# From dense experts to top-2 experts by scattered rows, in a one-core attention and mixture-of-experts block

## The chip, the cores and the metric

One core of a Trainium2 chip runs the kernel. The metric is the time on the device of one launch, in microseconds (us), as the median of several runs. The names of the engines are those of the profile: PE is TensorE's matmul, PEld its weight load, DVE is VectorE, ACT is ScalarE, POOL is GpSimd, SP is SyncE, which here only starts DMAs.

## The reference, cut to what matters

```python
h = layernorm(x) * (1 + ca) + sa                  # x: (8, 256, 128); modulations from c
x = x + ga * attention(h)                         # 16 heads of 8, softmax over 256 keys
h = layernorm(x) * (1 + cb) + sb                  # xt: 2048 tokens of 128
logits = xt @ gate_w.T; scores = softmax(logits)  # 8 experts
idx = top_k(scores + gate_b, 2)[1]
weights = scores at idx
cw = sum(one_hot(idx, 8) * weights, axis=1)       # two of eight weights differ from 0
h1 = xt @ w1.T + b1; h3 = xt @ w3.T + b3          # for each expert, 256 columns each
a = swiglu(h1 * h3)        # g, l interleaved; min(g, 7) * sigmoid(1.702 g) * (clip(l, -7, 7) + 1)
routed = sum over e of cw[e] * (a[e] @ w2[e].T + b2[e])
shared = swiglu((xt @ sw1.T + sb1) * (xt @ sw3.T + sb3)) @ sw2.T + sb2
x = x + gb * (routed + shared)
```

Everything is float32. The matmuls that need the accuracy split an operand into a high and a low part in a reduced format (f32r), and one product is then three matmuls: high by high, low by high, high by low.

## The kernel before, in words

The 2,048 tokens are 16 tiles of 128, two tiles to a batch. Tokens stay in SBUF (`xs`) from the first load to the end.

**Attention** is a software pipeline. `body(b, par)` is called for b from -2 to 7 on every engine (`bodies`, L296 on); the four batches 2 to 5 run in a hardware loop of two passes, the others are written out. Each body has 16 slots. In a slot, PE computes scores of one head of the next batch so that DVE can take the row maxima (L1117, L762), scores of the present batch with the maximum already in the operand (L1131), of which ACT takes the exponential (L537), and the sums with the values (L1145). Around these lie, at slots that a table at the top of the file fixes, the projections of batch b+2, the transposes and the output projection of batch b-1, and the residual (L788, L793). POOL splits the staged projections of batch b+2 into the operands of the scores (`copy_group`, L422 and L425: four groups, five instructions each). SP moves four small rows of maxima per half batch (L363).

**The second norm and the gate** of the first 12 tiles lie in the last body, as wide operations over 12 tiles: moments (L842), square root by a table function on ACT (L556), normalisation (L858), transposes (L1208), modulation and split (L565, L567, L864), gate matmuls of 8 columns, exponential (L572), then the choice of two experts on DVE as a chain of operations on 96 columns (L885 to L912). The weights of the experts by token (`cw`) are transposed and go through a DRAM scratch, so that a broadcast can bring a row of them to all partitions.

**The experts** are dense: four chunks of 512 tokens, each with nine experts (the shared one is number 0). `first_layer` is 12 matmuls of 512 columns (L1062 to L1064) in two halves, `second_layer` one matmul pass of float32 (L1317) that adds into one bank over all nine. ACT evicts with the bias (L644, L653) and takes the sigmoid (L681); DVE multiplies and clips (L979, L982, L988, L991) and forms the product with (l + 1) (L1034); POOL multiplies by the token's expert weight (L453, from `cwB`, which SP loads by broadcast, 256 KB an expert, L385) and by the sigmoid (L462). The first chunk carries beside it what is left of the last batch and the norm and gate of the last four tiles. Chunks 1 to 3 are a hardware loop. ACT scales the result by the gate (L688), PE transposes it back (L1323), DVE adds the residual (L1040) and SP stores it.

The order within an engine is the order in which the code issues; engines meet at semaphores, each by its own name (`stage_ready`, `exp_done`, `x_ready`). No scheduler moves anything.

## Time and profile before

| what | value |
|---|---|
| median of the runs | 364.14 us (362.31 to 369.06) |
| profiled execution | 365.1 us |
| instructions | 6669 |
| busy: PE, DVE, ACT, POOL | 324.1, 289.1, 224.5, 191.0 us |
| attention, from the start to the first dense expert | 0 to 201.8 us |
| one steady batch | 19.45 us |
| one dense expert of 512 tokens | 3.63 us |
| bytes moved by DMA | 14.81 MB |

The profiled execution is within the runs' spread, so its rows can be summed against the median to within a microsecond. Busy times of the engines overlap. A row of the timeline has the start and the length in us, the engine, the line of the program, what it writes and reads, and at its end in brackets how long the engine stood idle before it and on whom it waited. The stages are told apart by the busy time in windows, where PEclk is the granted clock of TensorE as a share of full speed.

### The profile page before, as it was taken

Reading aid. Unit: us, or ns where it says so; the run is one execution under the profiler, and the core shown is the slowest. Engines: PE = TensorE matmul, PEld = TensorE weight load, DVE = VectorE, ACT = ScalarE, POOL = GpSimd, SP = SyncE. Lnnn points to the kernel's source line nnn. Section 1 sums busy time; section 2 is a strip of 40 time slices with the busy share of each in tenths; the row PEclk is TensorE's granted clock in tenths of the full one; section 3 lists DMA queues with packets and bytes.
Section 4 is the critical chain, followed back from the end, with each engine's and each line's share of the span. In section 5 each row is a group of like instructions: output and inputs, shape, how many; then the busy total and the mean of one; then the engine's idle time right before and its main releaser. Section 6 shows DMA issues by size and latency. Waiting matters only on the chain.

```text
span 365.1 us, 6669 instructions
## 1 busy us (share of the span) xinstructions
PE 324.1 (89%) x1948; PEld 238.8 (65%) x1948; DVE 289.1 (79%) x577; ACT 224.5 (62%) x413; POOL 191.0 (52%) x256
## 2 busy tenths in 40 slices
PE   2368898999999999999599998869999999999974
PEld 2355666777777786867387675646777777776741
DVE  2779767788888888887642689997899999998982
ACT  1444678787878778777794457562645545464441
POOL 2079927474645555578000044744557577666770
PEclk9978999999999999999885899996999999999995
DMA  6800000000000000000000051102112311121210
GB/s 194 322 7 0 4 3 4 4 2 5 4 2 4 2 2 2 1 4 3 4 0 0 7 115 53 55 17 79 35 57 86 85 52 64 59 85 57 77 38 30
DMA packets 8071, 14.81 MB, mean 41 GB/s; under 512 B 2008, under 2 KB 2400, under 8 KB 7920
## 3 DMA queue, kind: packets, MB, share of 16 engines
q1 hardware_dynamic: 8032, 14.51, 12.5%
q8 instruction: 11, 0.18, 0.2%
q14 instruction: 12, 0.10, 0.1%
q10 hardware_dynamic: 16, 0.02, 0.0%
HBM read 13.15 MB, written 1.11 MB: 39 GB/s over the span
## 4 chain that ended last, share of the span: by engine, by line
PE 72%; DVE 11%; ACT 6%; issue 5%; DMA 3%; POOL 1%; POOLq 1%; DVEq 0%; SPq 0%; ACTq 0%
PE bank L1062 12%; PE bank L1064 11%; PE bank L1063 11%; PE bank L1145 9%; PE bank L1117 7%; PE bank L1317 7%; PE bank L1131 7%; DVE M L762 3%; PE bank L1175 2%; DMA F<-in_wmod 1%; PE bank L1160 1%; DMA cwB<-cw_scratch 1%; DVE F L1034 1%; DVE st L799 1%; PE bank L1187 1%
## 5 line engine op out<-in xcount | busy, mean ns | idle before, releaser
L762 DVE TENSOR_REDUCE M<-bank 128x2 f32<-128x512 f32 x128 | 85.5, 683 | 16.0 <-PE bank L1117 15.4
L462 POOL TENSOR_TENSOR F<-F 128x512 f32<-128x512 f32 x35 | 45.6, 1303 | 91.4 <-DVE F L1034 91.4
L537 ACT ACTIVATE F<-bank 128x512 f32<-128x512 f32 x128 | 73.6, 600 | 12.3 <-PE bank L1131 10.8
L1062 PE MATMUL bank<-Kx,w13h 128*128 (+1 forms) x144 | 70.4, 489 | 0.5 <-DVE F L988 0.5
L1117 PE MATMUL bank<-Kx,Qst 128*128 128x512 f32 x128 | 58.8, 464 | 8.5 <-DVE M L762 5.9
L425 POOL TENSOR_SCALAR Kx<-stage,cols 128x256 fp32r<-128x256 f32 x128 | 60.2, 490 | 0.0
L644 ACT ACTIVATE F<-bank,b 128x512 f32<-128x512 f32 x36 | 24.8, 688 | 54.9 <-PE bank L1064 54.9
L1131 PE MATMUL bank<-Qst,Kx 128*128 128x256 f32 x256 | 53.6, 295 | 4.8 <-ACT F L537 4.8
L1064 PE MATMUL bank<-Kx,w13h 128*128 (+1 forms) x144 | 57.5, 400 | 0.0
L1063 PE MATMUL bank<-Kx,w13l 128*128 (+1 forms) x144 | 57.5, 399 | 0.0
L422 POOL TENSOR_TENSOR Qst<-stage,zcol 128x256 fp32r<-128x256 f32 x32 | 19.8, 620 | 70.7 <-DVE stage L752 58.6
L1131 PEld LDWEIGHTS bank<-Qst,Kx 128*128 128x128 f32 x256 | 48.3, 198 | 10.8 <-ACT F L537 5.5
L453 POOL TENSOR_TENSOR F<-F,cwB 128x512 f32<-128x512 f32 x32 | 46.6, 1456 | 1.2 <-DMA cwB<-cw_scratch 1.2
L1317 PE MATMUL bank<-F,w 128*128 128x512 f32 x72 | 39.9, 637 | 4.4 <-POOL F L462 3.5
L1062 PEld LDWEIGHTS bank<-Kx,w13h 128*128 128x128 f32 x144 | 27.8, 193 | 14.7 <-issue 8.3
L1145 PE MATMUL bank<-F,Vb 128*32 128x256 f32 x512 | 36.0, 401 | 1.0 <-ACT F L537 0.7
L1117 PEld LDWEIGHTS bank<-Kx,Qst 128*128 128x128 f32 x128 | 24.6, 193 | 18.1 <-DVE M L762 9.9
L1063 PEld LDWEIGHTS bank<-Kx,w13l 128*128 128x128 f32 x144 | 27.7, 193 | 12.2 <-issue 7.2
L520 ACT ACTIVATE hiS<-bank,cols 128x512 fp32r<-128x512 f32 x32 | 23.4, 733 | 16.6 <-PE bank L1064 14.8
L991 DVE TENSOR_SCALAR F<-F 128x512 f32<-128x512 f32 x36 | 32.4, 900 | 1.2
L979 DVE SCALAR_TENSOR_TENSOR F<-bank,b,F 128x512 f32<-128x512 f32 x36 | 26.7, 743 | 7.0 <-ACT F L644 6.9
L1064 PEld LDWEIGHTS bank<-Kx,w13h 128*128 128x128 f32 x144 | 27.6, 192 | 6.4
(139 smaller groups left out, 568.8 us busy)
## 6 DMA issues: line engine op xcount, KB each, us to landing
cwB<-cw_scratch SPq DMA_DIRECT2D x32, 256.0 KB, 3.2
F<-in_w SPq DMA_DIRECT2D x1, 2304.0 KB, 11.2
xs<-in_x SPq DMA_DIRECT2D x4, 256.0 KB, 4.8
Qst<-mhl SPq DMA_DIRECT2D x64, 4.0 KB
out_y<-ga_b SPq DMA_DIRECT2D x4, 256.0 KB
w<-in_w SPq DMA_DIRECT2D x1, 576.0 KB, 12.1
F<-in_wmod SPq DMA_DIRECT2D x1, 384.0 KB, 4.7
w<-in_w SPq DMA_DIRECT2D x1, 256.0 KB, 4.9
```

What stands on the lines that cost most here:

```text
L425: last = pool.tensor_scalar(Kx[:, par, J * g + j, :], stage[:, 1, g, :].bitcast(fp32), cols[:, 3 + j:4 + j], 0.0, ALU.mult, ALU.add)
L453: pool.tensor_tensor(X[r], pg[r], cwB[:, r, :], ALU.mult).then_inc(x_ready, 1)
L462: pool.tensor_tensor(av[r], X[r], sg[r], ALU.mult).then_inc(a_ready, 1)
L537: act.activation(pt[i % PE_RING], bank[ST_BANK + i % 2][:], ACT.Exp, scale=SCALE)\
L762: dve.tensor_reduce(out=M[:, par, i % 2, 2 * (i // 2):2 * (i // 2) + 2], in_=bank[S_BANK + i % 2][:].rearrange("p (a k) -> p a k", a=2), a ...
L1062: pe.matmul(out, hi, rhi, start=True, stop=False)
L1063: pe.matmul(out, lo, rhi, start=False, stop=False)
L1064: return pe.matmul(out, hi, rlo, start=False, stop=True)
L1117: pe.matmul(bank[S_BANK + i % 2][:], Qst[par][:, g, qt * P:(qt + 1) * P], Kx[:, par, 2 * pair:2 * pair + 2, :].rearrange("p a b -> p (a b) ...
L1131: last = pe.matmul(bank[ST_BANK + h % 2][:, k * S:(k + 1) * S], Kx[:, par, h, k * P:(k + 1) * P], Qst[par][:, h // J, :], start=True, stop ...
L1145: last = pe.matmul(bank[PV_BANK][32 * j:32 * j + 32, (g % 2) * S:(g % 2 + 1) * S], V[par][:, k, h, :], pt[h % PE_RING][:, k * S:(k + 1) * ...
L1317: last = pe.matmul(bank[Y_BANK][:], w2[:, n, :], av[n % R], start=False, stop=n == NX - 1)
```

## The change

`SC = NC - 1`: the first three chunks (batches 0 to 5, 12 tiles, 1,536 tokens) no longer pass through all eight experts. Only the fourth chunk (batches 6 and 7) stays dense.

- **Rows.** After the residual of a batch, its two tiles are normalised one token to a partition: moments, a start value and three Newton steps for the inverse root (`newton`, on POOL, for the last batches on DVE; ACT's square root table is not loaded for it), then `token_rows` writes 128 modulated floats to a token, ACT copies them for the second expert (`rows_copy`, slot 9), and the same rows are transposed for the gate and the shared expert. Beside each row stand two words: where its result goes, and its weight.
- **Destinations.** The routing runs in five groups of tiles (four tiles in bodies 4 and 5, four in body 6, then 2, 2 in body 7 and 4 at the end), and the rank of a token within its expert comes from matmuls with a triangular matrix of ones. A token goes to row rank of the expert's region in DRAM.
- **Scatter.** POOL writes the rows to these regions by 24 indirect DMAs of 128 rows of 520 bytes (`scatter`, L665): 8 at the start of body 6, the others after the last body. The regions are filled with zeros by one DMA of 7.7 MB that ACT starts in the first body.
- **Table.** DVE turns the counts into a table of 31 tiles (24 full ones and up to 7 for the remainders): first row and expert.
- **Tiles.** SP reads the first row of a tile from the table into a register and loads 128 rows. PE reads the expert's number into a register and addresses the weights by it. Tiles go in 16 pairs through transposes, four matmuls of 512 columns each (one of them the bias), evict, product, clip, sigmoid, transposes, second layer. ACT multiplies by the weight, and POOL scatters 128 rows of 512 bytes for each tile to `pair_rows` (`pair_out`, L698), at the row of the token's first or second choice.
- **Sum.** The shared expert of the three chunks runs before the tiles. During the last dense chunk PE adds, for each routed chunk, b2, the shared second layer and eight transposing matmuls of the two rows per token.
- **Loops.** Every hardware loop is written out.

```diff
-    cwd = nc.dram_tensor("cw_scratch", (NE, NT * P), fp32, kind="Internal").ap()
+    SC = NC - 1
+    ST = SC * CT
+    SB = SC * CW // S
+    CAP = ST * P
+    NTILE = 2 * ST + NE - 1
+    NPAIR = (NTILE + 1) // 2
+    ROW = D + 2
+    NROWS = (NE - 1) * CAP + NTILE * P
+    RT = 12
+    YR = 4
...
-            for b in range(-2, 2):
-                body(b, b % 2)
-            with e.Fori(0, (NB - 4) // 2) as i:
-                body(2 * i + 2, 0)
-                body(2 * i + 3, 1)
-            for b in range(NB - 2, NB):
+            for b in range(-2, NB):
                 body(b, b % 2)
...
+            for g in range(4):
+                sp.wait_ge(scat[g], scattered(g))
+            for i in range(NTILE):
+                first = sp.value_load(tab[0:1, i:i + 1], min_val=0, max_val=NROWS - P)
+                if i >= RT:
+                    sp.wait_ge(y_ready, (i - RT) // 2 + 1)
+                    sp.wait_ge(didx_ready, (i - RT) // 2 + 1)
+                sp.dma_start(hs[:, i % RT, :], slots_d[bass.ds(first, P), :]).then_inc(hs_in[i // 2 % (RT // 2)], DMA)
...
+            def destinations(c):
+                if c == 2:
+                    pool.wait_ge(scat[0], scattered(0))
+                pool.iota(h2row[c % 2][:, :, :, D].bitcast(mybir.dt.int32), pattern=[[P, CT], [CAP, 2]], base=c * CW,
+                          channel_multiplier=1).then_inc(iota_done, 1)
...
+                for t in range(n):
+                    for k in range(2):
+                        pool.indirect_dma_start(
+                            out=slots_d, out_offset=bass.IndirectOffsetOnAxis(ap=idx[:, g, k * n + t:k * n + t + 1], axis=0),
+                            in_=rows[:, (T.start + t) % CT, k, :], in_offset=None, bounds_check=NROWS - 1,
+                            oob_is_err=False).then_inc(scat[g], DMA)
...
             def body(b, par):
+                if b == 0:
+                    constants()
+                if 2 <= b < NB - 1:
+                    if b % 2 == 0:
+                        if b == 6:
+                            scatter(0)
+                        destinations((b - 2) // 2)
+                    newton(b - 2)
+                    token_rows(b - 2)
...
+            for q in range(NPAIR):
+                pair_out(q)
...
+            def rows_copy(r):
+                rows, t0 = batch_rows(r)
+                act.wait_ge(h2row_ready, r + 1)
+                if r == 4:
+                    act.wait_ge(scat[0], scattered(0))
...
+                    if b == -2 and i == 1:
+                        act.wait_ge(idle_zero, 5)
+                        act.dma_start(slots_d.rearrange("n w -> (n w)")[0:FILL_P * FILL_N * D]
...
+                for k, i in enumerate(pair_tiles(q)):
+                    e = chosen[i] = pe.value_load(tab[0:1, NTILE + i:NTILE + i + 1], min_val=1, max_val=NE)
...
+                    pe.matmul(out, ones[0:2, :], bias2[:, bass.ds(e, 1), :].rearrange("p a b -> p (a b)"), start=True, stop=False)
+                    pe.matmul(out, hi, wh, start=False, stop=False)
+                    pe.matmul(out, lo, wh, start=False, stop=False)
+                    last = pe.matmul(out, hi, wl, start=False, stop=True)
```

**POOL, at the start of body 6.** Before, after the splits for batch 7 (`Qst`, `Kx`) came the clearing of the buffer for the transposed weights and the last splits of the experts' weights:

```order
L422 TENSOR_TENSOR Qst<-stage,zcol 128x256 [waits st_mm]
L425 TENSOR_SCALAR Kx<-stage,cols 128x256 x4
L301 REGISTER_ALU
L301 COMPARE_AND_BRANCH
L437 MEMSET stage 128x2048 [waits copied]
L413 TENSOR_SCALAR w13h<-F 128x512 [waits w13_in]
L415 TENSOR_TENSOR w13l<-F,w13h 128x512 [waits w13hi]
L413 TENSOR_SCALAR w13h<-F 128x512 [waits w13_in]
L415 TENSOR_TENSOR w13l<-F,w13h 128x512 [waits w13hi]
```

Now the scatter of the first four tiles stands there (`slot_rows`), and behind it, waiting for it to land (`scat0`), the iota and the Newton steps of batch 4 (`rstd`, `std`):

```order
L589 TENSOR_TENSOR Qst<-stage,zcol 128x256 [waits st_mm,stage_ready]
L592 TENSOR_SCALAR Kx<-stage,cols 128x256 x4
L665 DMA slot_rows<-F,gaB 14746x130 [waits h2row_ready,rows_copied,w_ready,iota_done,idx_ready,filled]
L665 DMA slot_rows<-F,gaB 14746x130 x7
L619 IOTA F 128x8 [waits scat0]
L627 TENSOR_TENSOR r_6<-rstd 128x2 [waits rs_ready]
L629 TENSOR_TENSOR r_6<-r_6,std 128x2 [waits row_step]
L631 TENSOR_SCALAR r_6<-r_6 128x2 [waits row_step]
L633 TENSOR_TENSOR rstd<-rstd,r_6 128x2 [waits row_step]
```

They end in the rows of batch 4 (`F<-xs`), for which ACT waits:

```order
L633 TENSOR_TENSOR rstd<-rstd,r_6 128x2 [waits row_step]
L641 TENSOR_SCALAR F<-xs,mv,rstd 128x128 [waits cb_ready,row_step]
L641 TENSOR_SCALAR F<-xs,mv,rstd 128x128
L646 TENSOR_TENSOR F<-F,cwB 128x2x128 [waits row_step]
L649 TENSOR_TENSOR F<-F,cwB 128x2x128 [waits row_step]
```

The splits of the weights moved to earlier bodies, and this chain took their place.

**DVE, between the attention and the experts.** Before, the first chunk's products and clips ran here with the small steps of the last norm put between them:

```order
L988 SCALAR_TENSOR_TENSOR F<-bank,b,F 128x512 [waits t1l_ready]
L991 TENSOR_SCALAR F<-F 128x512 [waits pl_ready]
L979 SCALAR_TENSOR_TENSOR F<-bank,b,F 128x512 [waits sg_ready,t1g_ready]
L982 TENSOR_SCALAR F<-F 128x512 [waits pg_ready]
L1034 SCALAR_TENSOR_TENSOR F<-F 128x512 [waits x_ready,lc_ready]
L988 SCALAR_TENSOR_TENSOR F<-bank,b,F 128x512 [waits t1l_ready]
L991 TENSOR_SCALAR F<-F 128x512 [waits pl_ready]
```

Now the last two links of the Newton steps of the last four tiles and their normalisation (into `Vb`) stand ahead of the first low part of a tile of rows (`Kx<-bank,Kx`) and of everything of the pairs:

```order
L1236 TENSOR_TENSOR r_6<-rstd 128x2 [waits route]
L1238 TENSOR_TENSOR r_6<-r_6,std 128x2 [waits route]
L1240 TENSOR_SCALAR r_6<-r_6 128x2 [waits route]
L1242 TENSOR_TENSOR rstd<-rstd,r_6 128x2 [waits route]
L1271 TENSOR_SCALAR Vb<-xs,mv,rstd 128x128 [waits route]
L1271 TENSOR_SCALAR Vb<-xs,mv,rstd 128x128 x3
L1582 TENSOR_TENSOR Kx<-bank,Kx 128x256 [waits hTh_ready] x3
L1588 TENSOR_TENSOR gaB<-wrep,gaB 128x2 [waits hs_in0]
L1582 TENSOR_TENSOR Kx<-bank,Kx 128x256 [waits main_mm,hTh_ready]
L1597 TENSOR_TENSOR Vb<-bank,F 128x512 [waits h1_ready]
L1604 TENSOR_SCALAR Vb<-Vb 128x2x128 [waits p_ready]
L1605 TENSOR_SCALAR Vb<-Vb 128x2x128
```

So the small chain is no longer interleaved; the pairs stand behind the whole of it.

**PE, an expert against a pair.** Before, an expert's matmuls read weights at fixed places, and the only waits were for the evicts of earlier banks and for `a_ready`:

```order
L1062 MATMUL bank<-Kx,w13h 128x512 [waits pg_ready]
L1063 MATMUL bank<-Kx,w13l 128x512
L1064 MATMUL bank<-Kx,w13h 128x512
L1062 MATMUL bank<-Kx,w13h 128x512
L1063 MATMUL bank<-Kx,w13l 128x512
L1064 MATMUL bank<-Kx,w13h 128x512
L1316 REGISTER_ALU
L1317 MATMUL bank<-F,w 128x512 [waits a_ready]
L1062 MATMUL bank<-Kx,w13h 128x512 [waits pl_ready]
L1063 MATMUL bank<-Kx,w13l 128x512
L1064 MATMUL bank<-Kx,w13h 128x512
```

Now one pair has transposes of the rows (L2026) and of the gated product (L2059), and for each of its two tiles a load into a register (TENSOR_LOAD) and the matmuls at the address made from it:

```order
L2026 MATMUL bank<-ident,wrep 128x128 [waits hs_in5,hTl_ready]
L2026 MATMUL bank<-ident,wrep 128x128
L2059 MATMUL bank<-ident,hiS 128x128 [waits aT_ready,pa_ready]
L2059 MATMUL bank<-ident,hiS 128x128
L2040 TENSOR_LOAD gaB [waits p_ready,hTl_ready]
L2040 ISA x2
L2045 ISA
L2045 MATMUL bank<-Kx,rankc 128x512
L2046 ISA
L2046 MATMUL bank<-w13h,Kx 128x512
L2047 MATMUL bank<-w13h,Kx 128x512
L2048 REGISTER_ALU
```

A tile has 4 matmuls of 512 columns for 128 rows where an expert had 12 for 512 tokens, and between them stand instructions of PE's own queue.

## Rows read from the trace of the kernel before

**Rows 1.** The page: span, busy time, throughput of 40 slices, chain by engine.
```profile
span 365.1 us, 6669 instructions
PE 324.1 (89%) x1948; PEld 238.8 (65%) x1948; DVE 289.1 (79%) x577; ACT 224.5 (62%) x413; POOL 191.0 (52%) x256
...
GB/s 194 322 7 0 4 3 4 4 2 5 4 2 4 2 2 2 1 4 3 4 0 0 7 115 53 55 17 79 35 57 86 85 52 64 59 85 57 77 38 30
...
PE 72%; DVE 11%; ACT 6%; issue 5%; DMA 3%; POOL 1%; POOLq 1%; DVEq 0%; SPq 0%; ACTq 0%
```

**Rows 2.** Windows: stretch, us; busy (count) of PE, PEld, DVE, ACT, POOL; PEclk, DMA, GB/s.
```profile
105.80:125.25 19.45, 18.80 (x170) 14.60 (x164) 16.38 (x33) 15.75 (x33) 9.88 (x20) 1.00 0.01 3
157.30:173.90 16.60, 15.79 (x137) 11.53 (x137) 13.33 (x27) 11.44 (x24) 14.35 (x19) 1.00 0.01 3
173.90:201.80 27.90, 23.44 (x174) 18.25 (x176) 12.32 (x52) 19.01 (x38) 0.00 (x0) 0.74 0.01 2
190.00:202.00 12.00, 11.92 (x70) 9.38 (x73) 4.07 (x14) 5.24 (x12) 0.00 (x0) 0.52 0.00 1
...
280.00:314.00 34.00, 34.00 (x135) 24.47 (x133) 32.28 (x47) 18.14 (x30) 23.12 (x18) 1.00 0.22 71
```

**Rows 3.** Timeline of PE near the end; one row of the waits from 280 to 348.
```profile
336.62 1.02 PE L1317 MATMUL bank<-F,w 128*128 128x512 f32 x2
...
337.71 0.40 PE L1063 MATMUL bank<-Kx,w13l 128*128 x1
...
340.25 1.02 PE L1317 MATMUL bank<-F,w 128*128 128x512 f32 x2
...
350.90 0.39 PE L1064 MATMUL bank<-Kx,w13h 128*128 x1
...
PEld bank L1062 <- issue: 4.1, 17, 0.2
```

**Rows 4.** A copy of ACT (timeline) and the chain's step on L1253.
```profile
35.44 1.04 ACT L621 ACTIVATE gaB<-gt 128x1024 f32<-128x1024 f32 x1
...
37.61 1.80 PE bank L1253 x16
```

**Rows 5.** Lines of one steady batch: busy us, mean ns, idle before.
```profile
L425 POOL TENSOR_SCALAR Kx<-stage,cols 128x256 fp32r<-128x256 f32 x16 | 7.6, 490 | 0.0
...
L788 DVE TENSOR_TENSOR rt<-bank,ga_b 128x256 f32<-128x256 f32 x1 | 0.4, 415 | 0.0
L551 ACT ACTIVATE cch<-bank 128x256 fp32r<-128x256 f32 x1 | 0.4, 385 | 0.4 <-PE bank L1187 0.4
```

**Rows 6.** Timelines of POOL and ACT in the batch that starts at 157.3.
```profile
162.49 1.81 POOL L437 MEMSET stage<- 128x2048 f32 x1
...
167.73 0.37 ACT L502 ACTIVATE mhl<-bank 8x256 fp32r<-8x256 f32 x1 [0.72 <-PE bank L1160]
```

**Rows 7.** DMA issues with KB each and us to landing; one step of the chain.
```profile
cwB<-cw_scratch SPq DMA_DIRECT2D x32, 256.0 KB, 3.2
...
cT<-in_cT SPq DMA_DIRECT2D x1, 4.0 KB, 1.6
...
208.57 2.35 DMA cw_scratch<-stage
```

**Rows 8.** POOL's two-input pass (page), and two small operations of DVE (timeline).
```profile
L462 POOL TENSOR_TENSOR F<-F 128x512 f32<-128x512 f32 x35 | 45.6, 1303 | 91.4 <-DVE F L1034 91.4
...
240.13 0.19 DVE L906 TENSOR_REDUCE r<-cw 128x4 f32<-128x32 f32 x1
...
243.84 1.19 DVE L905 TENSOR_TENSOR cw<-xn,rev 128x32 f32<-128x32 f32 x1
```

**Rows 9.** Timeline of the last batch: table load, the wait behind it, routing.
```profile
178.02 1.28 ACT L537 ACT_TABLE_LOAD   x1
...
179.96 0.51 PE L1131 MATMUL bank<-Qst,Kx 128*128 128x256 f32 x2 [4.13 <-ACT F L537]
...
202.32 0.26 DVE L904 TENSOR_TENSOR xn<-xn,r 128x96 f32<-128x96 f32 x1
```

More of the change, by code:

```diff
@@ L401, in _ @@
+            for n in range(R + 1, NX):
+                expert_weights(n)
+            for c in range(NC):
+                store(c)
+            sp.wait_ge(dram_out, NC * DMA)
         @block.gpsimd
@@ L470, in _ @@
-            chunk(0)
-            with pool.Fori(1, NC) as c:
-                chunk(c)
+                pool.wait_ge(yx_ready, n + 1)
+                pool.wait_ge(sg_ready, n + 1)
+                if n >= R:
+                    pool.wait_ge(w2_mm, n - R + 1)
+                for slot in range(YR):
+                    pool.wait_ge(ysc[slot], DMA * pairs_in(slot))
+                pool.tensor_tensor(av[r], X[r], sg[r], ALU.mult).then_inc(a_ready, 1)
+            for n in range(NX):
+                if n > 0:
+                    gate(n - 1)
+                expert(n)
@@ new lines, in _, with slots_hT @@
+            pe.wait_ge(w2_in, DMA)
+            pe.wait_ge(small_in, 5 * DMA)
+            pe.wait_ge(table, 1)
+            def slots_hT(q):
+                if q == 0:
+                    pe.wait_ge(ot_ready, G * NB)
+                if q >= 1:
+                    pe.wait_ge(hTl_ready, q)
+                pe.wait_ge(hs_in[q % (RT // 2)], hs_loaded(q))
+                for k, i in enumerate(pair_tiles(q)):
+                    at = k * P
+                    last = pe.transpose(bank[HT_BANK][:, at:at + P], hs[:, i % RT, 0:D], ident[:])
+                last.then_inc(hT_mm, 1)
@@ new lines, in _ @@
+            slots_hT(0)
+            slots_hT(1)
+            for q in range(NPAIR + 2):
+                if q + 2 < NPAIR:
+                    slots_hT(q + 2)
+                if q >= 2:
+                    slots_aT(q - 2)
+                if q < NPAIR:
+                    slots_main(q)
+                if q >= 2:
+                    slots_y(q - 2)
+                if q == 3:
+                    normed2T()
+                if q == 6:
+                    gate(4)
+                if q in (7, 8, 9):
+                    cwT_chunk(q - 7)
+                if q == 13:
+                    cwT_chunk(SC)
```

1410 lines of the change are left out of this document (1028 added, 382 removed).

## The prediction, on record before the changed kernel ran

> **What bounds the kernel now.** The page comes first: TensorE (PE) is busy 89% of a span of 365.1 us and carries 72% of the chain of work that ended last [rows 1]. The runs have a median of 364.14 us; the profiled one is 1 us above it, and the sum below is made against the profiled one. Then the busy time by windows [rows 2], which shows four regimes. A steady attention batch takes 19.45 us, with PE busy for 18.80 and VectorE (DVE) for 16.38: PE bound, with DVE 3.1 us behind. The batch at 157.3 takes 16.6. The last one takes 27.9, from 173.9 to 201.8, and the granted clock is 0.74 in it. A stretch of 34 us in the dense experts has PE busy for all of it. So the reader should see that PE's work sets the time nearly everywhere, and that POOL is idle half the time: it is the engine that the change loads.
>
> **The dense experts.** An expert of 512 tokens is 12 first-layer matmuls of 512 columns at a pace of 0.23, (340.25 - 337.71) / 11, and one of float32 in the second layer (two passes): from one L1317 to the next is 340.25 - 336.62 = 3.63 us [rows 3]. The whole stage lies between 201.8 and 365.1, 163 us for 4 x 9 experts. The last first-layer matmul starts at 350.9 and ends near 351.3; from there to the end of the span is a tail of 13.8 us.
>
> **What the change takes and adds, part by part.**
>
> *Attention up to the last batch.* Before, it starts at 173.9.
> - Start: 6 more matmuls, ACT copies for the modulation rows and unrolled bodies; by 1.04 us for an ACT copy of 1024 columns and 1.8 us for the sixteen pieces of L1253 [rows 4], + 2.5 (between 1.0 and 4).
> - Batches 2 to 5: each has two transposes more (0.3), one ACT evict (0.38), one 256-column subtraction (0.42) and two aggregates with three linked tiny operations on DVE (0.2 each as in rows 8, about 1.1 in all) [rows 5, 8]. PE has 0.65 us free of 19.45, DVE 3.1 us, so I take 2.2 us a batch as exposed, 9 for four. Bounds: 0 (all of it in DVE's gap) and 3.5 a batch, with the 27 linked operations of routing at 0.22 in the same gap (6 in one or two batches).
> - The batch at 157.3 is the place that matters. POOL copies for batch 7 until L437 starts at 162.5, 5.2 us after the batch's start [rows 6]. Now 8 row scatters stand behind that, then an iota that waits for all eight to land, 12 linked operations of `newton` and 4 of `token_rows`; ACT copies those rows at slot 9, where L502 ran at 167.73, 10.4 us into the batch. What an indirect DMA costs POOL the trace does not show. Bounds: 0.49, POOL's cheapest pass over 128x256 [rows 5], and 3.2, the landing of a 256 KB broadcast [rows 7]. I take 1.3, the price of POOL's pass over two inputs [rows 8], since writing 128 row addresses is a loop over as many elements. Sum: 5.2 + 8 x 1.3 + 2.0 for the landing (between 1.6 for 4 KB and 2.35 for the scratch [rows 7]) + 0.2 + 12 x 0.2 + 1.9 = 22.1. That is 11.7 after ACT's slot 9, and ACT, which holds the exponentials behind it, stands still; + 12. By 0.49 it is + 5, by 3.2 it is + 27.
>
> The last batch then starts at 173.9 + 2.5 + 9 + 12 = 197.4.
>
> *The last batch.* Norm and gate of 12 tiles leave it: a table load of 1.28 us and the wait of 4.13 us behind it, the 96-column routing, most of some 70 gate matmuls [rows 9]. Taking 27.9 - 20 = 7.9 us off gives 217.4. It lies just above the 19.45 of a steady batch.
>
> *Between it and the first tile* nothing of PE's is long: DVE has the tail of batch 7 (3.4), the routing of the last groups (1.8), the 23 operations of the table of tiles (6.8 by 0.25 to 0.29 [rows 9]), the shared expert's halves (7.8) and gate (4.0), moments and seeds (1.6), 24 linked operations for the last four tiles' root (4.9) and their normalisation (1.1): 31.4 us in one row. With 5 for waits between engines and 2.1 for the landing of the first rows, 38.5 us, to 255.9. Bounds: 27 (half of the shared work in the last batch's gaps) and 46, if POOL's 16 remaining scatters (at 3.2 each, 51 us) hold back the first load, since every load waits for all of them. At 1.3 they take 21 us and are hidden.
>
> *The 31 tiles*, in 16 pairs. PE per pair: eight matmuls of 512 columns at 0.23, four transposes at 0.13 and two second-layer ones of 128 columns at 1.80 / 8 = 0.225 [rows 4], 2.8; DVE 2.6 by its operations (0.42, 0.2, 0.7, 2 x 0.25 or more, 0.4, 0.4); ACT 2.4; POOL 2 x 1.3 = 2.6. Each tile also makes PE read its expert from SBUF into a register, in order, between matmuls. Bounds: 0.2, the issue gap before a weight load [rows 3], and 1.6, the landing of 4 KB [rows 7]; I take 0.5 a tile, nearer to the first, as no DMA is in it. So 3.8, and 3.9 with the odd wait: 62 us, and 7 for transposes, gate and routing of the last chunk put between: 324.9.
>
> *The last dense chunk*: 9 x 12 matmuls x 0.23 = 24.8, 7 x 0.9 for the second layer (the other two lie in the tail), three combinations of 3.6 (8 identity matmuls each) and three back-transposes of 0.55 are 43.6; 13.8 tail as before [rows 3], 4.6 for waits on loads of the pair rows: 62, to 386.9.
>
> *Clock and ports.* Where PE's work was thin, in the last batch, the granted clock fell to 0.52 for 12 us (1.2 of 2.4 GHz), which costs up to 12 x 0.48 = 5.8 us [rows 2]. The prologue and the pairs are thin throughout; I take one and a half such stretches, 9 us. DVE is stretched while POOL works: 1.19 us at L905, where an operation of that size otherwise takes 0.19 [rows 8]; + 4 (0 to 10). **The sum is 400 us**, 10% slower.
>
> The Trainium skill, "DMA: Bandwidth & Descriptors", section "Latency and other measured facts", gives a register load from SBUF a floor of about 600 ns; by it the pairs would be at 4.0 in place of 3.8 and the estimate 403. No row here shows such a load.
>
> **The rivals.**
> - *POOL's scatters bound (0.20).* For it: DVE and POOL lock each other out, as rows 8 show, and a third of DVE's work in a pair reads and writes SBUF alone. With c for the price of an indirect DMA on POOL: from c = 2.0 us on, POOL's two per pair are above PE's 3.9. At 2.6, the batch at 157.3 gains 8 x 1.3 = 10.4 and the pairs 16 x (5.2 - 3.9) = 20.8: about 430; at 3.2 it is 453. Against it: POOL's two-input pass costs 1.3 to 1.65 in the same company. The Trainium skill, "SBUF — State Buffer", section "SBUF: two separate sides", says that GpSimd cannot write DMA descriptors while a DVE operation in a two-port mode holds the shared pair; that this shows in the time is this rival.
> - *The zero fill holds ACT (0.05).* 7.7 MB at the 322 GB/s of the page's second slice [rows 1] is 24 us. If ACT waits for it rather than issue it for 0.45, the start moves by that: 424.
> - *No change (0.10).* Batches 2 to 5 cost nothing (- 9), a scatter costs 0.49 (- 7), pairs at 3.1 (- 13) and no clock loss (- 9): 362.
> - *Faster (0.09).* PE stays the bound in the pairs, so a pair is 2.8 us (- 17.6); this needs a register load that hides and it decides from a pair under 2.9 us on. PE is then dense, which takes the clock term away (- 9), and the chains in front of it must lie under PE's matmuls too (- 9 in the batches, - 7 at 157.3, - 7 ahead of the pairs): 350. For it: PE loses 27 of 36 experts, 27 x 3.63 = 98 us of matmuls, and gets back 16 x 2.8 = 45 for the pairs and, for the shared expert of three chunks, 3 x (2.7 + 3.6) = 19. Against it: the order in each queue is fixed, and a pair's matmul waits for evict, product, sigmoid, transpose one after the other.
> - *PE at half clock through the pairs (0.06).* 2.8 us of matmuls at 1.2 GHz is 5.2 with the loads: 16 x 1.3 = + 21: 421.
>
> **How the numbers follow.** My forecast has 0.50 and spans 380 to 417: - 9 - 7 - 4 for the cheap ends of batches, scatter and contention, and + 17 for the dear ones. Two per cent, 7.3 us, is about what a measurement of this kernel tells from no change. Slower is 0.50 + 0.20 + 0.05 + 0.06 = 0.81, the same 0.10, faster 0.09. The range reaches down to 366, which leaves out the faster case and the lower part of no change (0.13), and up to 436, which takes in the scatter rival up to c = 2.7 and leaves out the rest of it (0.07).
>
> **What would show it.** The last batch should start near 197, with ACT waiting at its slot 9 of the batch before for POOL; if it starts by 180 that step is wrong. The scatters should sit on POOL about 1.3 us apart. A pair should take 3.9 us with PE busy some 70% and its idle time ended by DVE or by its own sequencer. The dense chunk should take some 48 us and the tail 14. I am wrong altogether if an indirect DMA costs POOL over 2 us, or if all the linked chains fit in gaps.

## The result, and the profile after

The changed kernel takes 434.29 us in the median of four runs (426.49, 428.15, 440.44 and 442.46), the kernel before 363.3 us. The ratio is 1.175 (95% interval 1.166 to 1.185); it is made of the two shorter runs, which had a mean granted clock of 0.88, since the other two ran at 0.84 and 0.83, for a reason that stays open. The kernel is slower, and by more than the 400 us forecast: the median lies above the 380 to 417 of the forecast itself and 2 us inside the upper end of the range (366 to 436). The profiled execution is the one of 428.15 us.

The page, as in [rows 1], with the clock by 40 slices:

```profile
span 426.4 us, 6853 instructions
PE 328.8 (77%) x1942; PEld 235.7 (55%) x1942; DVE 272.2 (64%) x738; ACT 208.2 (49%) x441; POOL 204.4 (48%) x352
...
PEclk9985999989999999997598869557996698998896
...
PE 42%; POOL 20%; issue 13%; DVE 13%; ACT 8%; DMA 3%; SPq 0%; POOLq 0%; ACTq 0%; DVEq 0%
...
slot_rows<-b ACTq DMA_DIRECT2D x1, 7488.0 KB, 37.5
```

PE is busy for 328.8 us where it was for 324.1 [rows 1]: the change took away two thirds of the eight experts' products of three chunks (12,288 rows through an expert became 31 tiles of 128) and PE's busy time did not fall, and no engine is busy for more than 77%. The clock row has 5s and 6s in it, at the half of full speed. The windows, as in [rows 2], say where:

```profile
77.65:99.95 22.30, 20.10 (x165) 15.35 (x164) 17.50 (x37) 15.86 (x33) 18.47 (x40) 0.92 0.01 3
145.95:169.27 23.32, 20.27 (x171) 15.55 (x170) 21.94 (x60) 16.68 (x34) 15.41 (x36) 1.00 0.01 3
191.88:202.00 10.12, 1.80 (x13) 1.40 (x11) 3.08 (x10) 0.96 (x3) 7.25 (x20) 0.78 0.05 16
202.00:214.00 12.00, 10.70 (x68) 7.65 (x68) 4.63 (x15) 5.14 (x12) 1.12 (x1) 0.62 0.00 0
256.00:276.00 20.00, 4.98 (x25) 3.43 (x24) 15.18 (x57) 3.94 (x8) 0.00 (x0) 0.75 0.14 33
276.80:292.80 16.00, 16.00 (x35) 9.38 (x36) 5.29 (x16) 3.57 (x9) 0.00 (x0) 0.50 0.00 0
306.50:340.50 34.00, 29.93 (x120) 19.64 (x121) 18.24 (x61) 17.15 (x43) 11.65 (x12) 0.80 0.16 42
340.50:358.60 18.10, 15.18 (x69) 9.76 (x69) 11.27 (x34) 9.97 (x31) 9.83 (x10) 0.98 0.24 74
```

A steady batch takes 22.2 to 23.8 us for 19.45. In the batch before the last PE does almost nothing for 10 us, and then works at 0.62. Ahead of the pairs it is busy for 5 us of 20, and the first pairs run at 0.50 throughout. By landmarks of the two timelines the span divides like this (a batch's landmark is ACT's copy of the maxima at slot 0, L502 and L758; the last batch is counted from 1.5 us ahead of it, where [rows 2] has 173.9, so the rows overlap by that much):

| stretch | before | after | forecast | measured change |
|---|---|---|---|---|
| start to batch 2 | 81.2 | 86.5 | + 2.5 | + 5.2 |
| batches 2 to 5 | 77.5 | 93.2 | + 9 | + 15.6 |
| batch before the last | 16.65 | 34.4 | + 12 | + 17.7 |
| last batch | 27.9 | 25.1 | 20 in all | - 2.8 |
| to the first pair's matmuls | | 39.2 | 38.5 | |
| 16 pairs | | 81.4 | 69 | |
| last dense chunk and tail | | 68.2 | 62 | |

The overshoots, 15.1 up to the last batch, 5.1 in it, 0.7, 12.4 and 6.2, are 39.5 us; the forecast had set 13 of them down in one lump for the clock and the ports. 400 + 39.5 - 13 is 426.5.

**The batch before the last.** POOL's timeline, where [rows 6] had the clearing of a buffer (start, length in us, engine, line, operation, and in brackets the idle time before it and what ended it):

```profile
183.20 1.21 POOL L665 DMA_INDIRECT slot_rows<-F,gaB  x1 [0.18 <-issue]
184.71 0.98 POOL L665 DMA_INDIRECT slot_rows<-F,gaB  x1 [0.30 <-issue]
...
192.38 0.97 POOL L665 DMA_INDIRECT slot_rows<-F,gaB  x1 [0.30 <-issue]
194.73 0.15 POOL L619 IOTA F<- 128x8 int32 x1 [1.38 <-DMA slot_rows<-F,gaB]
...
198.19 1.58 POOL L641 TENSOR_SCALAR F<-xs,mv,rstd 128x128 f32<-128x128 f32 x2
```

ACT's timeline, with the copy of the maxima and the copy of the rows at slot 9:

```profile
191.88 0.37 ACT L758 ACTIVATE mhl<-bank 8x256 fp32r<-8x256 f32 x1 [0.72 <-PE bank L1811]
201.41 0.42 ACT L815 ACTIVATE F<-F 128x256 f32<-128x256 f32 x1 [9.16 <-POOL F L649]
```

And the chain of waits, PE's next maxima:

```profile
206.71 1.86 PE bank L1792 x16
```

After the first, the scatters follow each other at 1.27 us (0.97 and 0.30 to the next). The last lands 1.4 us after POOL is done with it, then come 12 Newton steps and the rows, and ACT stands 9.16 us. PE comes back at half clock: L1792 takes 1.86 us in the chain where it had taken 1.00 to 1.07.

**A steady batch.** DVE and PE at the first slots of a batch:

```profile
158.18 0.47 DVE L1154 BATCH_NORM_STATS2 st<-xs 128x6 f32<-128x128 f32 x2
158.68 0.25 DVE L1207 BATCH_NORM_AGGREGATE mv<-st 128x2 f32<-128x6 f32 x2
...
159.60 0.42 DVE L1220 TENSOR_SCALAR rstd<-r 128x2 int32<-128x2 int32 x1
159.92 0.68 DVE L1115 TENSOR_REDUCE M<-bank 128x2 f32<-128x512 f32 x1
...
160.74 0.47 PE L1764 MATMUL bank<-Kx,Qst 128*128 128x512 f32 x1 [2.03 <-DVE M L1115]
```

The moments and the linked start value stand in one piece in front of a maximum, and PE waits for it, 2.0 to 2.2 us in three of four batches and 0.8 in the other (7.1 us in five waits from 77.65 to 169.27).

**Ahead of the pairs.** The rows of the second pair lie loaded, and PE waits for the first pair's low part, which stands on DVE behind the last norm:

```profile
274.10 0.69 PE L2026 MATMUL bank<-ident,wrep 128*128 128x128 f32 x2 [12.85 <-DVE Kx L1582]
```

**A tile** on PE, at 2.4 GHz:

```profile
298.33 0.49 PE L2045 MATMUL bank<-Kx,rankc 2*128 x1 [0.38 <-issue]
298.75 0.50 PE L2046 MATMUL bank<-w13h,Kx 128*128 x1
299.09 0.39 PE L2047 MATMUL bank<-w13h,Kx 128*128 x1
299.32 0.40 PE L2048 MATMUL bank<-w13l,Kx 128*128 x1
299.64 0.49 PE L2045 MATMUL bank<-Kx,rankc 2*128 x1
```

From one L2045 to the next are 1.31 us, where four matmuls at 0.23 would be 0.92. An undisturbed pair takes 3.6 to 3.9 us from evict to evict, as forecast; with transposes and gate of the last chunk beside it 4.4 to 4.9; and at 1.2 GHz 5.0 to 8.6.

### The profile page after: what moved, and what is told of

The parts are those of the page before. It is cut to its first block, busy times and chain, and to the rows that moved or that the text cites. A ratio compares the mean times of both kernels' runs of the same rounds, so it can differ in the third digit from the quotient of the medians.

```text
span 426.4 us, 6853 instructions
## 1 busy us (share of the span) xinstructions
PE 328.8 (77%) x1942; PEld 235.7 (55%) x1942; DVE 272.2 (64%) x738; ACT 208.2 (49%) x441; POOL 204.4 (48%) x352
## 4 chain that ended last, share of the span: by engine, by line
PE 42%; POOL 20%; issue 13%; DVE 13%; ACT 8%; DMA 3%; SPq 0%; POOLq 0%; ACTq 0%; DVEq 0%
POOL Kx L592 7%; PE bank L1703 4%; PE bank L1704 4%; PE bank L1705 4%; PE bank L1792 3%; PE bank L2045 3%; PE bank L2046 3%; POOL Qst L589 2%; PE bank L1764 2%; POOL F L641 2%; PE bank L2135 2%; PE bank L2048 2%; PE bank L2047 2%; PE bank L1778 2%; POOL slot_rows L665 2%
## 5 line engine op out<-in xcount | busy, mean ns | idle before, releaser
L698 POOL DMA_INDIRECT pair_rows<-F,gaB x31 | 30.6, 987 | 85.1 <-ACT F L980 80.0
L1792 PE MATMUL bank<-F,Vb 128*32 128x256 f32 x512 | 38.6, 424 | 0.7 <-ACT F L793 0.7
L665 POOL DMA_INDIRECT slot_rows<-F,gaB x24 | 23.7, 987 | 30.5 <-issue 30.5
L1582 DVE TENSOR_TENSOR Kx<-bank,Kx 128x256 fp32r<-128x256 f32 (+1 forms) x16 | 6.7, 416 | 35.9 <-ACT Kx L951 35.9
L1703 PE MATMUL bank<-hhl,wrep 128*128 128x256 f32 x64 | 21.5, 335 | 3.3 <-DVE hhl L1097 3.3
L1676 DVE SCALAR_TENSOR_TENSOR Vb<-bank,b,F 128x512 f32<-128x512 f32 x9 | 6.7, 749 | 26.7 <-ACT F L1038 26.7
L1105 DVE TENSOR_TENSOR stage<-bank,hiS 128x512 fp32r<-128x512 f32 x32 | 21.8, 682 | 2.8 <-ACT hiS L776 2.8
L1038 ACT ACTIVATE F<-bank,b 128x512 f32<-128x512 f32 x9 | 6.2, 689 | 34.6 <-PE bank L1705 34.6
L1792 PEld LDWEIGHTS bank<-F,Vb 128*32 128x32 f32 x512 | 14.2, 117 | 12.5 <-issue 3.4
L723 POOL TENSOR_TENSOR F<-F 128x512 f32<-128x512 f32 x6 | 7.7, 1279 | 27.3 <-DVE F L1659 27.3
L1704 PE MATMUL bank<-hhl,wrep 128*128 128x256 f32 x64 | 20.0, 312 | 0.0
L1705 PE MATMUL bank<-hhl,wrep 128*128 128x256 f32 x64 | 19.8, 310 | 0.0
L2045 PE MATMUL bank<-Kx,rankc 2*128 x31 | 18.1, 585 | 2.1 <-issue 1.8
## 6 DMA issues: line engine op xcount, KB each, us to landing
slot_rows<-b ACTq DMA_DIRECT2D x1, 7488.0 KB, 37.5
```

What stands on the lines that cost most here:

```text
L665: pool.indirect_dma_start(out=slots_d, out_offset=bass.IndirectOffsetOnAxis(ap=idx[:, g, k * n + t:k * n + t + 1], axis=0), in_=rows[:, (T ...
L698: pool.indirect_dma_start(out=pair_d, out_offset=bass.IndirectOffsetOnAxis(ap=didx[:, i:i + 1], axis=0), in_=yrow[q % YR][:, k, :], in_off ...
L1703: pe.matmul(out, hi, rhi, start=True, stop=False)
L1704: pe.matmul(out, lo, rhi, start=False, stop=False)
L1705: return pe.matmul(out, hi, rlo, start=False, stop=True)
L1792: last = pe.matmul(bank[PV_BANK][32 * j:32 * j + 32, (g % 2) * S:(g % 2 + 1) * S], V[par][:, k, h, :], pt[h % PE_RING][:, k * S:(k + 1) * ...
```

## The experiments

Theory A is the prediction's: chains between engines (DVE, POOL, ACT) end at a slot where ACT or PE stands in order behind them. Its rivals are that the work itself is more than fits (full engines, POOL's ports, unrolled code), and for the pairs that PE's register loads, or the clock, set their length. All runs are edits of the changed kernel except one. As their totals differ by the clock of the pairs, the verdicts rest on stretches of one profiled execution each, by the same landmarks. Kernels in which nothing before a landmark was changed show how far these stretches repeat. The batch before the last took 34.4 or 34.5 in six of them and 36.1 in the seventh. The stretch up to batch 6 took 101.7 to 102.9 at a granted clock of 0.97 or 0.98 and 104.7 to 104.8 at 0.93. The pairs, in kernels that leave them as they are, took 65.8 to 81.7, and their length goes with the clock, which stands beside it. A pair's result is ACT's product with the weight, L980.

| kernel | up to batch 6 from slot 9 of batch 1 | batch before the last | last evict of attention to first pair's result | first to last pair's result | granted clock in it | from there to the end | runs, us |
|---|---|---|---|---|---|---|---|
| changed | 102.0 | 34.4 | 55.2 | 65.8 | 0.89 | 67.8 | 426.5 to 442.5 |
| third_buffer | 104.7 | 23.5 | 55.0 | 81.7 | 0.64 | 67.0 | 415.1 to 435.4 |
| newton_once | 104.6 | 32.4 | 55.6 | 66.1 | 0.89 | 67.6 | 423.9 to 439.8 |
| spread_seed | 106.3 | 34.3 | 55.1 | 79.2 | 0.67 | 66.9 | 438.7 to 448.2 |
| spread_rows_late | 95.6 | 32.4 | 55.2 | 76.1 | 0.72 | 66.8 | 422.4 to 433.4 |
| fixed_expert | 102.0 | 34.4 | 54.5 | 76.2 | 0.68 | 66.4 | 429.0 to 435.7 |
| no_bias | 104.8 | 34.4 | 48.7 | 57.2 | 0.92 | 67.3 | 412.2 to 416.4 |
| dummies | 102.2 | 34.5 | 55.1 | 81.7 | 0.64 | 66.8 | 436.9 to 443.1 |
| dummies_long | 102.9 | 34.4 | 48.7 | 77.8 | 0.69 | 66.7 | 431.7 to 442.0 |
| last_norm_later | 101.7 | 36.1 | 48.7 | 82.1 | 0.64 | 67.1 | 420.2 to 438.4 |
| store_first | 102.0 | 34.4 | 55.0 | 71.8 | 0.78 | 64.1 | 428.5 to 442.2 |
| four_edits | 95.5 | 23.4 | 48.7 | 82.1 | 0.64 | 65.4 | 415.7 to 420.4 |

### third_buffer

```diff
-        rowbuf = F[:, 0:5, :]...
+        rowbuf = F[:, 0:7, :]...              # three buffers of rows, one for two batches
...
-                if c == 2:
-                    pool.wait_ge(scat[0], scattered(0))
...
-                        if b == 6:
-                            scatter(0)
                         destinations((b - 2) // 2)
                     newton(b - 2)
                     token_rows(b - 2)
+                    if b == 6:
+                        scatter(0)
```

> A third buffer of rows, so that nothing waits for the first scatter: POOL makes the rows of batch 4 first and then issues the eight scatters, ACT and DVE drop their waits for them. Theory A (the batch before the last is long because ACT stands 9.2 us at slot 9 for rows that stand behind 8 scatters, their landing and 12 Newton steps, and PE comes back at 1.2 GHz): the rows are ready at about 183.0 + 0.2 + 3.3 + 3.2 = 189.7, ahead of slot 9 at 191.9, so the stall goes and with it some 5 us of low clock and refilling: 12 to 15 us less, about 414 on the scale of the changed kernel's 427. Theory B (the eight scatters cost wherever they stand, since POOL or its ports are the scarce thing): at most 3 us less.

The stall is gone: ACT's copy of the rows follows slot 9 at once, in ACT's timeline:

```profile
194.83 0.37 ACT L756 ACTIVATE mhl<-bank 8x256 fp32r<-8x256 f32 x1 [0.72 <-PE bank L1806]
195.11 0.40 ACT L811 ACTIVATE F<-F 128x256 f32<-128x256 f32 x1
205.56 0.37 ACT L756 ACTIVATE mhl<-bank 8x256 fp32r<-8x256 f32 x1 [0.88 <-PE bank L1806]
```

and POOL's timeline has the first of the scatters behind them:

```profile
193.04 1.21 POOL L663 DMA_INDIRECT slot_rows<-F,gaB  x1 [0.41 <-issue]
```

The batch took 23.5 for 34.4, 10.9 less, and the last batch, where the eight scatters now run, took 24.4 after its landmark, inside the 23.4 to 25.4 of the kernels that keep the old place (in four_edits it took 27.0). Theory A holds for this stretch. The profiled run does not show it in its total (435.4), as its pairs took 81.7 for 65.8. Runs of like clock do: 415.1 at a mean of 0.895, against 426.5 and 428.2 at 0.88 for the changed kernel, and 429.8 to 435.4 at 0.84 to 0.86, against 440.4 and 442.5 at 0.84 and 0.83.

### newton_once and spread_seed

```diff
# newton_once, on POOL
-                for n in range(3):
+                for n in range(1):
# spread_seed, on DVE
-                    if 2 <= b and i == ST2_AT:
-                        batch_moments(b - 2)
-                        for n in range(3):
-                            batch_seed(b - 2, n)
+                    # moments at slot 2, the three steps at slots 3, 4, 5 (last body as before)
```

> One Newton step in place of three for batches 0 to 4 on POOL (8 linked operations of 0.275 us fewer in each of bodies 2 to 6; the inverse root is less accurate). Theory A (POOL is late in the steady batches: PE's weight load for the scores waits 7.5 us in four batches for the split copies that stand behind the rows): 2.2 us less a batch of POOL, of which 1.9 is PE's wait, so 7 us in bodies 2 to 5 and 2.2 in body 6, 9 in all. Theory B (the steady batches are longer by DVE's chain at slot 1 and PE's own extra work): only body 6 gains, 2 us.

> DVE's moments and the three linked operations of the start value, which stand in one piece at slot 1, are spread over slots 2 to 5 in bodies 2 to 6, between the maxima. Theory A (PE waits for the maxima behind this piece, 2.0 us at 160.7, once a batch): 1.4 to 1.8 us less a batch, 6 to 8 us in bodies 2 to 5; body 6 may lose up to 1 us, as POOL's rows start later only if DVE is later than POOL, which it is not. Theory B (DVE is full in these batches at 18 to 22 us busy of 23 and only POOL's chain or the sum of work counts): within 2 us.

With 2.2 us less of POOL in each batch the steady ones took no less: 104.6 at a clock of 0.93, where third_buffer, unchanged up to there, has 104.7 at the same clock. The batch before the last took 2.0 less. So POOL's length is on the path only there, although the chain gives POOL 20% in the changed kernel: with one Newton step it stood 35.8 us in these batches waiting for DVE's staged projections, 8.9 more than in third_buffer, so what POOL saved it waited.

Spreading the start value took most of PE's wait away (2.8 us for 7.1, and its first batch fell to 19.4), but POOL now stood 8.0 us for it, and ACT 8.9 us at slot 9 in four waits for rows. A miss: I had said that the rows had slack. They have none, and the wait changed its place.

### spread_rows_late

```diff
 # as spread_seed, and
-    ROWS_AT, X2T_AT, H2_AT, H2L_AT = 9, 12, 13, 14
+    ROWS_AT, X2T_AT, H2_AT, H2L_AT = 13, 12, 13, 14
```

> As spread_seed, and ACT copies the rows of the second expert at slot 13 rather than 9. In spread_seed PE no longer waited for the maxima, but ACT stood 8.9 us in four batches at slot 9 for rows that POOL now made later. Theory A3 (steady batches lose 3.5 us each because a chain DVE, POOL, ACT of fixed length must end at slot 9, and its head displaces the maxima): with both ends free, the batches fall to 19.5 to 21 us, 8 to 12 us less over four batches, and a granted clock of 1.00 in them; body 6 gets 3 us shorter too, as its slot comes later. Theory B3 (the batches are full, DVE by 22 of 23 us, and a chain moved only waits elsewhere): they stay at 22 to 24.

```profile
77.70:97.06 19.36, 18.67 (x165) 14.58 (x164) 17.26 (x37) 15.90 (x32) 15.87 (x35) 1.00 0.01 3
97.06:119.44 22.38, 19.74 (x167) 14.87 (x166) 18.59 (x38) 16.63 (x35) 18.24 (x41) 1.00 0.01 3
```

These are the windows of batches 2 and 3. With both ends of the chain free the stretch took 95.6 for 102.0, the clock stayed at 1.00, and PE's waits for the maxima fell from 7.1 to 2.8 us. That is 6.4 of the 15.6, less than the 8 to 12 expected, and a part of it is the clock: the two batches that the changed kernel also ran at 1.00 gained 1.0 us each, the two that it ran at 0.92 and 0.93 gained 2.9 and 1.4. The rest lies in batches whose PE is busy for 18.7 to 20.3 us and whose DVE for 17 to 21: more work on both, and no single wait that I could take away. It stays open how it divides.

### before_unrolled

```diff
 # the kernel before
-            with e.Fori(0, (NB - 4) // 2) as i:
+            for i in range((NB - 4) // 2):
 # and the same for the loops over chunks
```

> The kernel before with its two hardware loops (bodies 2 to 5, dense chunks 1 to 3) written out, nothing else. The changed kernel has the same. Theory E (unrolling costs by code that has to be brought in; part of the 5 us at the start and of the longer batches is that): 2 to 6 us more, spread evenly. Theory F (unrolling is free, and the loss at the start is the 6 matmuls with their table of rows and the weights' load order): within 1 us of the kernel before.

The ratio to the kernel before is 0.995 (0.987 to 1.003): no cost in all. Its landmark of batch 2 stands at 86.0, as the changed kernel's 86.5, against 81.2, and it keeps these 4.7 us up to the last batch (180.0 for 175.4), which it ends level (203.2 for 202.8). So a start later by 5 us has been seen with unrolled code alone. But this stretch differs between kernels that are alike there: batch 1's landmark stood at 73.4 in one and 77.7 in another, so the cause is not settled, and one trace of each can't tell the code from such a difference. The zero fill is not it as a wait of ACT: it took 37.5 us to land, and ACT went on beside it.

### fixed_expert and no_bias

```diff
# fixed_expert
-                    e = chosen[i] = pe.value_load(tab[0:1, NTILE + i:NTILE + i + 1], min_val=1, max_val=NE)
+                    e = chosen[i] = 1 + i % NE
# no_bias
-                    pe.matmul(out, ones[0:2, :], bias2[:, bass.ds(e, 1), :]..., start=True, stop=False)
-                    pe.matmul(out, hi, wh, start=False, stop=False)
+                    pe.matmul(out, hi, wh, start=True, stop=False)
```

> PE takes the expert of a tile from a constant, not from a register loaded from SBUF (so the routed output belongs to other experts); all else is kept. Theory A (PE's queue is the path in the pairs; each load costs it the 0.36 us that stand as issue ahead of L2045, and the address arithmetic stays as constants, another 0.1): 31 x 0.4 = 12 us less in the pairs. Theory B (a pair's length is the chain evict, product, sigmoid, transpose between engines): under 3 us.

> The matmul of two rows that adds the bias is left out of each tile (so the routed output lacks b1 and b3). Between the starts of L2045 and L2046 lie 0.42 us and to L2047 another 0.34, where 512-column matmuls otherwise follow at 0.23. Theory A2 (a tile takes PE 1.31 us because this matmul costs 0.42 + 0.11; the register load is hidden behind it, as the tile still took 1.31 without it): 31 x 0.5 = 15 us less at 2.4 GHz, if the rest of the pair's chain can keep up, else a pair falls from 3.9 to some 3.2: 8 to 12 us. Theory B2 (a pair's 3.9 us is the chain of evict, product, sigmoid and transposes between engines): under 3 us, and PE's idle time takes its place.

Without the register load a tile took PE the same 1.31 us, and an undisturbed pair 3.9 to 4.0 between results: the load is hidden.

```profile
295.17 0.50 PE L2045 MATMUL bank<-Kx,rankc 2*128 2x512 f32 x1
...
296.48 0.49 PE L2045 MATMUL bank<-Kx,rankc 2*128 2x512 f32 x1
```

Without the matmul of two rows:

```profile
304.30 0.49 PE L2045 MATMUL bank<-w13h,Kx 128*128 x1 [0.38 <-issue]
304.63 0.39 PE L2046 MATMUL bank<-w13h,Kx 128*128 x1
304.86 0.40 PE L2047 MATMUL bank<-w13l,Kx 128*128 x1
305.18 0.50 PE L2045 MATMUL bank<-w13h,Kx 128*128 x1
```

A tile takes 0.88 us, an undisturbed pair 3.3, and the pairs 57.2 us. This is the only edit that shortened them, and the ratio fell to 1.134 (1.126 to 1.143). PE's own queue is therefore the path in an undisturbed pair at full clock, and the bias matmul costs 0.43 us a tile, 1.31 - 0.88. The clock was 0.92 over the pairs, the highest of all runs, for 0.89 in the changed kernel, so not quite all of the 8.6 us is the matmul.

### dummies and dummies_long

```diff
             slots_hT(0)
+            for _ in range(30):        # 56 in dummies_long
+                pe.matmul(bank[AT_BANK], w13h[:, 0, 0:P], w13h[:, 0, :], start=True, stop=True)
             slots_hT(1)
```

> 30 matmuls of 512 columns that nothing reads are put on PE between the first two transposes of rows, where it stands still for 13 us ahead of the pairs (12.85 us before L2026 at 274.1). Theory C (the pairs are long because the granted clock is at its lower level in them: 5.3 to 6.3 us a pair in such stretches, 3.9 at 2.4 GHz; it falls when PE has stood idle): the clock is at 1.0 when the first pair's matmuls start, the first three pairs take 3.9 rather than 5.3, 4 to 5 us less in all, and more if the later stretch at 1.2 GHz stays away too. Theory D (the clock's level in the pairs has nothing to do with the idle time ahead of them): no change, or 1 to 2 us more for dummies that end late.

> As the run with 30 unread matmuls, but with 56, so that PE is busy for 13 of the 13 us ahead of the pairs; with 30 they ended at 264.2, PE stood still for 6.0 us more, and the first pairs again ran at 1.2 GHz. Theory C (the level of the clock in the first pairs is set by PE's idle time just ahead): first pairs at 3.9 us and clock 1.0 from the first, 4 to 5 us less than the changed kernel up to the third pair. Theory D (it falls anyway at the pairs, whatever was ahead): first pairs at 5.3 to 6.3 again.

With 30, PE stood still for 6.0 us after them and the first three pairs took 5.0, 5.5 and 6.3 us, with 0.50 in their window. With 56, PE's timeline:

```profile
259.54 12.95 PE L2076 MATMUL bank<-w13h 128*128 128x512 f32 x56
...
275.13 0.49 PE L2045 MATMUL bank<-Kx,rankc 2*128 x1 [0.67 <-issue]
```

and the windows of its first pairs and of its later ones:

```profile
272.60:285.40 12.80, 10.32 (x41) 6.06 (x42) 5.72 (x17) 4.25 (x11) 0.00 (x0) 1.00 0.00 1
303.60:349.30 45.70, 43.16 (x121) 28.35 (x122) 17.85 (x61) 18.01 (x42) 11.65 (x12) 0.50 0.12 30
```

The first three pairs ran at 1.00 (3.5 us each from start to start, for 5.5), and the first result came 6.5 us earlier. So the level of the first pairs is set by what PE did just ahead. But from 303.6 on, the clock was at 0.50 for 45.7 us in a row, with PE busy for 43.2 of them. In the changed kernel it was down twice in the pairs and came back both times: 0.53 from 267.6 to 294.9, 0.97 up to 325.6, 0.57 up to 339.3, 0.98 after. What makes the later stretch short in one run and long in another stays open. The total gained nothing that the runs can show (431.7 to 442.0).

### last_norm_later, store_first and four_edits

```diff
# last_norm_later, on DVE: moments, start values and newton of batches 6 and 7 after pair 1,
# normalise2 after pair 2
# store_first, on SP
-            for n in range(R + 1, NX):
-                expert_weights(n)
-            for c in range(NC):
-                store(c)
+            for n in range(R + 1, 7):
+                expert_weights(n)
+            store(0)
+            for n in range(7, NX):
+                expert_weights(n)
+            for c in range(1, NC):
+                store(c)
# four_edits: third_buffer, spread_rows_late, last_norm_later and store_first together
```

> The moments, start values and 24 linked Newton operations of the last four tiles and their normalisation stand behind the first two pairs' products on DVE, not ahead of the first low part. Theory A (this chain is on the path: from 265.9 to 273.6 DVE works on it alone while the rows lie loaded and PE stands still): the first pair starts 7.5 us earlier, and DVE, busy for 13 us of 24 in the pairs, takes the chain in its gaps but for 1 to 3 us: 5 to 7 us less, measured at the first and the last pair's evicts. Theory B (the chain costs the same wherever it stands, as the pairs' own chain runs through DVE): the last pair ends within 2 us of where it did.

> SP issues the first store ahead of the last two broadcasts of expert weights. In the changed kernel chunk 0's sum is ready at 383.9, its store is issued at 396.5 behind these broadcasts, lands 3.6 us later, and only then DVE may fill the buffer for chunk 1, for which PE waits 3.8 us at 401.1 and then runs the 16 pieces of the combination in 3.1 us at 1.2 GHz where 1.95 is their time at 2.4. Theory A: 3.8 + 1.2 + 0.4, so 4 to 6 us less between the end of the pairs and the end. Theory B (the wait at 401.1 is a wait for the evict and the transposes as much, as the one at 384.0 is, where no store stood in the way: 2.7 us): 1 us less.

> Third buffer of rows, spread start values with rows copied at slot 13, the last norm behind the first pairs, first store ahead. If the gains are of separate places they add: 11 (the stall of the batch before the last) + 8 (batches) + 5 to 7 (ahead of the pairs) + 1 to 5 (the end) = 25 to 31 us less than the changed kernel's 427, so 396 to 402. Theory C adds that a PE which stands still less has its higher clock more, so that it could be below 396. The rival is that the clock gives none of it back and single gains overlap: 405 to 412. In neither case does it come near the 364 of the kernel before, as the dense stage it replaces was no longer than prologue, pairs and last chunk together.

The small chain of the last four tiles was on the path: PE's longest wait ahead of the pairs fell from 12.85 to 5.2 us, and the first pair's result came 6.5 us earlier. In the profiled run the last one did not, as its pairs took 82.1; the run of highest clock (420.2 at 0.89) is 6.3 us below the changed kernel's fastest. The store ahead gave 3.7 us between the last pair and the end, or 2.3 against the least of the kernels that are unchanged there (66.4). The 3.8 us wait of PE for the second chunk's sum became one of 2.7, the same as that for the first, which is evict, transposes and sum; the store had been 1.1 of it, and with it went some of the low clock behind.

All four together brought the first pair's result from 292.8 to 269.8, 23 us earlier, near the sum of the three edits that lie ahead of it. Its windows of the pairs:

```profile
254.00:270.00 16.00, 15.35 (x35) 8.78 (x34) 10.08 (x49) 3.55 (x9) 0.00 (x0) 0.50 0.00 0
285.80:338.00 52.20, 48.91 (x135) 32.11 (x136) 21.34 (x70) 20.19 (x49) 13.59 (x14) 0.51 0.12 32
338.00:351.80 13.80, 11.49 (x53) 7.33 (x53) 8.19 (x24) 7.79 (x24) 7.66 (x8) 0.98 0.25 66
```

For 52 us PE is busy for 94% at 1.2 GHz. The pairs took 82.1 against the 65.8 of the changed kernel's profiled run, so against that run 16 of the 23 us are given back. The median is 419.33 us, ratio 1.147 (1.140 to 1.154), 15.0 us below the changed kernel's. My 396 to 402 is missed and so is the rival's 405 to 412, and nothing shows theory C's addition that the clock would help. That the edits themselves brought the low clock is not shown either: the changed kernel's own runs, 426 to 428 and 440 to 442, lie as far apart as pairs of 66 and of 80 us do, and all six runs of this one (415.7 to 420.4, mean clock 0.84 to 0.86) look like its longer ones, against which the gain is 20 to 27 us. No version comes near the kernel before.

## Why the prediction came out as it did

- **The sign** came from the sum by stages: attention later, and prologue, pairs and last chunk together no shorter than the 163 us of dense stage that they replace. They took 188.8, for 169.5 forecast. The prologue (39.2 for 38.5) and the undisturbed pair (3.9) came out as sized.
- **The range** holds the median by luck in part. Every stage of the table came out longer than forecast, and 434 lies above 417, where the forecast's own span ends; the range went up to 436 to take in scatters of up to 2.7 us, and they cost 1.27. (The sum of that rival at 3.2 us, by its own terms 400 + 15.2 + 40, is 455 and not 453; nothing rests on it.)
- **The price of a scatter**, 1.3 us by POOL's two-input pass, was 1.27. The rival in which scatters bind from 2.0 us on was out: from the first pair's scatters on, POOL waited 33 us for ACT. Of 55 indirect DMAs 48 take 0.96 to 0.98 us, most of them with DVE at work beside them, and the others at most 1.21. By the Trainium skill's "SBUF — State Buffer", section "SBUF: two separate sides", a DVE operation in a two-port mode can keep GpSimd from writing descriptors; no stretch above 0.24 us of an indirect DMA shows here. The other direction shows: four of DVE's clips in the pairs (L1604, L1605), 0.27 to 0.29 us in nearly all others, began 0.6 us into an indirect DMA, took 0.50 to 0.53 and ended 0.12 us after it.
- **The batch before the last** was rightly named, and the stall was 9.2 us for 11.7. The term of 12 was mis-sized, 17.7: taking the wait out gave 10.9, 9.2 of stall and 1.7 around it, where PE came back at half clock. The other 6.8 are the batch's own extra length, 23.5 without the stall for 16.65 before, and the sum had counted that for batches 2 to 5 only.
- **Batches 2 to 5**: the term of 9 measured 15.6. The step said that DVE's extra operations were exposed in part. What was missed is that the chain from DVE over POOL to ACT has no slack at either end; freeing both gave 6.4, with a part of that due to the clock.
- **The last batch** was put at 20 and took 25.1. The sum took off what left it; the routing, the rows and the Newton steps of batch 5 that came in were counted nowhere. DVE did 83 operations in it, busy for 16.1 us, for 52 and 12.3 before.
- **The register load**, 0.5 us a tile, was wrong: without it nothing got shorter. The pair still came to 3.9, because the four matmuls that were counted at 0.92 take 1.31: the two-row matmul costs 0.43 where 0.23 was counted, and the other three 0.88 for 0.69. That the two errors, of 0.5 and 0.4 us, cancel is luck. The Trainium skill's "DMA: Bandwidth & Descriptors", section "Latency and other measured facts", gives a load a floor of about 600 ns; by it the pair would have been put 0.2 us longer. Nobody waits for the load here, so no run shows its price.
- **PE in a pair** was to be busy some 70%, with its idle time ended by DVE or its own sequencer. It was busy for 57.2 of 65.8 us, 87%, and of 7.9 us of idle time ACT ended 5.3.
- **The pairs**, 69 us for 81.4: here the lump for the clock was too small. It took 9 us from [rows 2] for all stages; the pairs alone differ by 16 us between profiled runs at a clock of 0.89 and of 0.64. The rival of half clock through the pairs, at 421 and 0.06, was the nearest to what happened and had too small a chance.
- **The last chunk and the tail**, 62 for 68.2: the tail held (13.2 for 13.8), the chunk took 55.0 for 48.2. PE's two waits for the sums of the routed rows took 6.5 us of it, where 4.6 had been put down for all waits, and the mean clock was 0.91.

## What to carry to other kernels

Work taken from an engine that was busy at full clock can be worth less than its busy time says: what replaced it here was short matmuls with gaps, in part at half clock, and PE's busy time came to 328.8 us for 324.1. Price each chain that ends at a fixed slot by both its ends, since moving one only moves the wait. And read a gain at the next landmark as well as in the total, and compare totals of runs with a like clock: 23 us gained ahead of a stage were 7 behind it in one profiled run, and 15 in the medians.
